# Edge records scattered from the sorted stage's own columns instead of staged copies

**Profile.** The page is one execution under the profiler, slowest core; times in us unless marked ns, Lnnn a source line. Parts: engine busy times, 40 slices in busy tenths (PEclk is TensorE's granted clock), DMA queues, the critical chain, the costliest instruction groups (busy, mean ns, idle before and its releaser), DMA issues. The chain is left out here.

```text
span 9800.5 us, 115897 instructions
## 1 busy us (share of the span) xinstructions
PE 6349.6 (65%) x24306; PEld 4288.7 (44%) x24307; DVE 5504.3 (56%) x10843; ACT 2240.7 (23%) x5461; POOL 5752.6 (59%) x6179
## 2 busy tenths in 40 slices
PE   1899915555325555665777767777488887955553
PEld 0455503443113333443555545555366664433342
DVE  7222205555577777565666666666666665144446
ACT  0111100000000000023555545555233333300001
POOL 0666657777207777204777637777077772077772
PEclk6999957777666888886777777777799999977766
DMA  0333315555203333215555445555344443333331
GB/s 12 110 120 128 122 49 172 156 156 156 87 26 102 102 103 103 73 49 134 150 154 153 129 143 154 152 154 141 96 128 127 127 128 116 144 102 102 103 102 57
DMA packets 627079, 1132.09 MB, mean 116 GB/s; under 512 B 256224, under 2 KB 364741, under 8 KB 607345
## 3 DMA queue, kind: packets, MB, share of 16 engines
q0 software_dynamic: 264640, 663.10, 24.3%
q1 hardware_dynamic: 348049, 456.05, 14.4%
q10 hardware_dynamic: 14112, 9.64, 0.4%
HBM read 926.77 MB, written 201.52 MB: 115 GB/s over the span
## 5 line engine op out<-in xcount | busy, mean ns | idle before, releaser
L1653 POOL DMA_INDIRECT ga_got<-h_table,src_at x1664 | 1692.9, 1017 | 1158.7 <-POOLq L1528 506.9
L1109 PE MATMUL ag_sum<-ag_got,ag_hot 128*128 128x257 f32 (+1 forms) x3328 | 1204.2, 525 | 953.2 <-DVE acc L1150 462.7
L1109 PEld LDWEIGHTS ag_sum<-ag_got,ag_hot 128*128 128x128 f32 x3328 | 830.2, 261 | 1327.1 <-DVE acc L1150 672.7
L1082 POOL DMA_INDIRECT ag_got<-vr_table,ag_at x832 | 809.8, 973 | 673.1 <-ACT ag_at L1093 420.0
L1082 POOL DMA_INDIRECT ag_got<-kr_table,ag_at x832 | 814.2, 979 | 658.3 <-ACT ag_at L1093 405.2
L1790 PE MATMUL ga_ps_sum<-ga_got,ga_hot 128*128 128x264 f32 x3328 | 1129.4, 489 | 59.5 <-DVE ga_got L1865 30.7
L2400 POOL DMA_INDIRECT ml_got<-p_table,ml_at x832 | 820.2, 986 | 477.8 <-ACT ml_at L2411 236.2
L1150 DVE TENSOR_TENSOR acc<-acc,ag_sum 128x257 f32 (+1 forms) x1664 | 701.2, 421 | 710.5 <-PE ag_sum L1109 542.7
L486 POOL DMA_INDIRECT sorted_rows<-sc_row,sc_at x782 | 753.2, 963 | 351.7 <-issue 193.3
L840 POOL DMA_INDIRECT hs_key<-kr_table,hs_at x832 | 794.5, 955 | 265.5 <-issue 237.5
L858 PE MATMUL hs_ps<-acc,hs_hot 128*128 x1664 | 604.4, 527 | 460.6 <-DVE hs_hot L874 460.4
(11 more groups left out here) (398 smaller groups left out, 9738.5 us busy)
## 6 DMA issues: line engine op xcount, KB each, us to landing
ga_place<-place_ext SPq DMA_DIRECT2D x416, 256.0 KB
hs_place<-place_ext SPq DMA_DIRECT2D x208, 256.0 KB, 3.5
kr_table<-acc SPq DMA_DIRECT2D x49, 1024.0 KB, 4.6
vr_table<-acc SPq DMA_DIRECT2D x49, 1024.0 KB, 7.0
kr_table<-rp_p_out SPq DMA_DIRECT2D x49, 1024.0 KB, 3.9
ga_got<-h_table,src_at POOLq DMA_INDIRECT x1664, 2.8
ml_attr<-in_edge_attr SPq DMA_DIRECT2D x832, 32.0 KB
hs_key<-kr_table,hs_at POOLq DMA_INDIRECT x832, 3.1
```

What stands on the lines that cost most here:

```text
L1082: pool.indirect_dma_start(got[:, g, q, 0:table_row], None, table, bass.IndirectOffsetOnAxis(ap=at[:, g, q:q + 1], axis=0)).then_inc(s_got[ ...
L1109: nc.tensor.matmul(p_sum[:, g, q, 0:row], hot[:, way, q, :], got[:, way, q, 0:row], start=True, stop=True).then_inc(s_summed, 1)
L1653: pool.indirect_dma_start(got[:, slot(g) + q, :], None, k.h_table, bass.IndirectOffsetOnAxis(ap=k.src_at[:, s:s + 1], axis=0))\
```

**Timings so far.**

| what | value |
| --- | --- |
| median of 3 runs | 9803.2 us (9793.94 to 9809.7) |
| the profiled execution: time, span | 9802.28 us, 9800.5 us |
| busy over the span: PE, DVE, POOL, ACT | 65%, 56%, 59%, 23% |
| indirect DMAs of the scatter (L486) | 782, starts from 249.5 to 1421.3 us |
| their busy time on POOL, and POOL's idle time just before them | 753.2 us, 351.7 us |
| POOL's copies L480 and L481, 196 of each | 38.5 us, 38.9 us |
| PE busy in 400 to 600 us, and granted clock | 200.00 us of 200, 1.00 |
| PE busy in 1262 to 1423 us; POOL busy in the same stretch | 0.00 us; 113.71 us of 161 |

**Computes.**

```python
k_r = jnp.einsum('nhd,rhde->rnhe', k, rel_att)     # 8 types x 6250 nodes x 256
v_r = jnp.einsum('nhd,rhde->rnhe', v, rel_msg)
key_e = k_r[etype, src]
val_e = v_r[etype, src]
att = (q[dst] * key_e).sum(-1) * rel_pri[etype] / sqrt_dk
seg = dst * r + etype
m = jax.ops.segment_max(att, seg, num_segments=s)
ex = jnp.exp(att - m[seg])
den = jax.ops.segment_sum(ex, seg, num_segments=s)
alpha = ex / den[seg]
hmsg = jax.ops.segment_sum(alpha[..., None] * val_e, seg, num_segments=s)
...
# then two graph-attention layers, an edge MLP with a sum per target, a typed sum per target
x = _layernorm(x + layer(x, ...))
```

**Modification.** The two staging buffers, the two copies, the semaphores of the staging and the loop are gone. The positions are kept as integers (the same SBUF words, read as int32), so VectorE's copy L448 makes the conversion. GpSimd issues each indirect DMA with a column of the positions and a column of the records as its operands. The groups of four columns are written out one after the other in the program, and group g waits for the DMAs of group g - 4 (before: g - 2).

```diff
-    at = sb("at", [P, 2, GW], i32)
-    row = sb("row", [P, 2, GW, 4])
     edge = sb("edge", [1, 4])
-    s_staged, s_edge, s_ends, s_go = sem("staged"), sem("edge"), sem("ends"), sem("go")
-    s_wrote = [sem(f"wrote{g}") for g in range(2)]
-    groups, rest = J // GW, J % GW
+    s_edge, s_ends = sem("edge"), sem("ends")
+    s_wrote = [sem(f"wrote{g}") for g in range(WAYS)]
+    groups = -(-J // GW)
+    columns = lambda g: range(g * GW, min(J, (g + 1) * GW))
...
-        def write(kk, g, turn, n=GW):
-            if after(kk, 2):
-
-                pool.wait_ge(s_wrote[g], turn * (16 * GW))
-            pool.tensor_copy(at[:, g, 0:n], k.position[:, ds(kk * GW, n)])
-            pool.tensor_copy(row[:, g, 0:n, :], k.rows[:, ds(kk * GW, n), :]).then_inc(s_staged, 1)
-
-            pool.wait_ge(s_staged, kk + 1)
-            pool.sem_inc(s_go, 1)
-            for q in range(n):
-                pool.indirect_dma_start(k.sorted_rows, bass.IndirectOffsetOnAxis(ap=at[:, g, q:q + 1], axis=0),
-                                        row[:, g, q, :], None).then_inc(s_wrote[g], 16)
-
-        grouped(pool, groups, write)
-        write(groups, groups % 2, groups // 2, rest)
...
+        for g in range(groups):
+            if g >= WAYS:
+
+                pool.wait_ge(s_wrote[g % WAYS], g // WAYS * (16 * GW))
+            for j in columns(g):
+                pool.indirect_dma_start(k.sorted_rows, bass.IndirectOffsetOnAxis(ap=k.position[:, j:j + 1], axis=0),
+                                        k.rows[:, j, :], None).then_inc(s_wrote[g % WAYS], 16)
+        for w in range(WAYS):
+            pool.wait_ge(s_wrote[w], sum(16 * len(columns(g)) for g in range(w, groups, WAYS)))
...
-        k.position = flat[:, 4 * J:5 * J]
+        k.position = flat[:, 4 * J:5 * J].bitcast(i32)
```

**After the run.** The kernel now needs 1.7% less time.

The changed kernel takes 9639.12 us (median; 9637.46 to 9642.73) against 9803.88 us (9793.94 to 9809.7): 164.8 us less, a ratio of 0.9833 with a 95% interval of 0.9816 to 0.9851. The profiled execution has a span of 9640.9 us.

The account below looks back on a forecast made before the run. GpSimd was taken to bound the stage before, the table stores after: 1260.5 us plus 7 to 10 us landing plus 10 us puts the next stage near 1279 instead of 1433 us, gaining about 154 us: 9650 us, range 9636 to 9678.

Parts of the forecast that it names:

- GpSimd sets the end before, the table stores after: End of the edge-record stage: GpSimd alone sets it before; afterwards the table stores do, next stage near 1279 us, not 1433.
- The pace of a scatter with direct operands: GpSimd's scatters taking columns directly: 0.96 + 0.30 = 1.26 us each, 782 of them ending at about 1234 us.
- The rival: Direct-column scatters issue slower, at 1.71 us like the gathers; scatters end near 1587 us, kernel about 9968 us; slower: chance 0.03.
- 0.84 us of a group is the copies and the wait for them: GpSimd's group of four columns: 5.88 us against 5.04 for four scatters; the rest, 0.84 us, is copies and waiting.
- The 196 groups come to about 165 us: GpSimd's saving over all groups of the stage once the copies and the wait for them are gone: about 165 us.
- The forecast of the last scatter's end, 1234 us: GpSimd's scatters: from a start near 248.5 us, 782 x 1.26 us ends at about 1234 us, 26 us ahead of other engines.
- The end of the stage: the term that was mis-sized: After the other engines' last work at 1260.5 us: store landing, then 10 us to the next stage, near 1279 us.
- The first term: Landing of the last table stores after the other engines' last work at 1260.5 us: 7 to 10 us, making about 1269.
- The second: Passage to the next stage after the stores land: 10 us, kept from the 10.9 us after the last scatter before.

**Why the time came out as forecast, and which reasons were wrong.**

**What made the gain.** The stage that writes the edge records beside the table computation ended with GpSimd's last scatter, 161 us after the other engines' last work on the tables. The change brought that scatter forward from 1422.29 to 1236.52 us, and the next stage starts 163.9 us earlier; the kernel takes 164.8 us less (9803.88 to 9639.12 us). The main cause is that GpSimd, which alone set the end of this stage, no longer stages: the copies, the wait for them, an increment of a semaphore behind that wait, and the rotation of two buffers had made up all but 1 us of the gain. The start of the next stage tells what each part was worth, taken away one after the other:

| what was taken away, in this order | next stage starts (us) | gain (us) | kernel, median (us) |
| --- | --- | --- | --- |
| nothing | 1433.15 | | 9803.88 |
| the loop (written out) | 1432.20 | 0.9 | 9802.4 |
| the separate increment behind the wait for the copies | 1342.09 | 90.1 | 9710.43 |
| the rotation of two buffers (four instead) | 1308.80 | 33.3 | 9675.13 |
| the wait for fresh copies (made one group ahead) | 1283.80 | 25.0 | 9651.85 |
| the copies: the changed kernel | 1269.21 | 14.6 | 9639.12 |

The medians come from four sessions, in which the kernel before took 9800.2 to 9806.6 us. The starts are of one profiled execution each; in four kernels whose stage ends with the table stores they lie between 1268.23 and 1270.50 us, so a gain is good to about 2 us, and the loop's 0.9 us can't be told from nothing. In the row of copies one group ahead the conversion of the positions has moved to VectorE's copy as well.

More than half of the gain, in this order, is one increment of a semaphore that nothing waits for. The copies and the wait for them come last and show 39.6 us of 163.9; on GpSimd itself they are worth 66 us, as the last scatter's end comes forward from 1302.50 to 1236.52 us, but the table stores let only 14.6 of the last 41 us through.

The order matters. The increment costs time only behind the wait for the copies: put back into the changed kernel, which has no copies, it left the time at 9640.11 us. So taking the copies away removes its cost as well, and the 90.1 us belong to the two together. That the rotation of two would cost as much without copies, or with the increment in place, was not measured.

**GpSimd sets the end before, the table stores after: right.** The prediction had the end pass to the table stores. After the change the last scatter ends at 1236.52 us, the last store is issued at 1262.57 us, and the next stage starts at 1269.21 us. With 72 of the 196 groups staged again (copies and wait, but no increment) the last scatter began 23.3 us later and the time stayed, 9642.79 us; with all groups staged in four buffers the stage ended 6.30 us after the last scatter, at 1308.80 us.

**The pace of a scatter with direct operands: right.** 1.26 us was forecast from scatters that follow one another; it is 1.26 us (0.96 busy, 0.30 idle), with no gap. The rival, a pace of 1.71 us as in the gathers that take their columns directly, didn't come. Its 0.70 us of idle time was a mean: in the kernel before, 1576 of the 1664 gathers waited 0.30 us each (480.2 us in all), and one waited 506.9 us for its stage to begin.

**"0.84 us of a group is the copies and the wait for them": right in size, wrong in what it names.** The sum by group was right, 5.88 us against 5.05. But 0.51 us of it was the increment: without it a group took 5.37 us, copies and wait still there. The trace names the copy as what ended the 0.80 us of idle time, and that reading hid the instruction between the wait and the scatter, which the profile doesn't count as busy. The 0.32 us left is the copies and their wait. The forecast didn't suffer from this, since the increment costs nothing without copies.

**"The 196 groups come to about 165 us": too low.** GpSimd gained 185.8 us. The gap of 20 us is in gaps and waits that one regular group doesn't show: six gaps before scatters inside groups, 2.19 to 4.90 us each, 18.3 us in all, of which 16.5 us lie above the usual 0.30; and 3.8 us of waits for the DMAs of two groups back. 195.5 groups x (5.90 - 5.05) + 16.5 + 3.8 gives 186.5 us. The forecast of the last scatter's end, 1234 us, was worked out from the pace and the start, and so left the gaps out as it should; it implied 188 us, 23 us more than 165, and the two should have been held against each other. That the kernel's gain, 164.8 us, is close to this 165 is chance: it is GpSimd's 185.8 us less what the stores didn't let through.

**The end of the stage: the term that was mis-sized.** The prediction added two terms to the other engines' last work at 1260.5 us: 8.5 us for the landing of the last stores, and 10 us up to the next stage, after the 10.9 us that passed in the kernel before from the last scatter's end. That gave 1279 us. Measured: 1269.21 us, 7.1 us after ScalarE's last copy ended at 1262.13 us. The first term was near: SyncE is through with its wait for the last store at 1268.6 us, 6.0 us after issuing it. The second should have been 0.6 us (1268.6 to 1269.21). The 10.9 us of before belong to GpSimd: 1.2 us after its last scatter's end (1422.29 us) its waits for the scatters are over, at 1423.5 us, and most of the rest is an instruction called DRAIN on its sequencer (POOLq), where the stage closes. Before, and after, each with the moment at which SyncE (SPq) comes to the close:

```profile
L508 SPq COMPARE_BRANCH  x1: 38/38/38, 1267.9 to 1267.9; - x1
...
L508 POOLq DRAIN  x1: 9045/9045/9045, 1423.7 to 1423.7; - x1
```
```profile
L497 POOLq DRAIN  x1: 4465/4465/4465, 1241.6 to 1241.6; - x1
...
L497 SPq COMPARE_BRANCH  x1: 38/38/38, 1268.6 to 1268.6; - x1
```

After the change the DRAIN is shorter and over by 1246.1 us, while the stores are still under way. The three kernels with two buffers had 9.04 us of it and 10.8 to 10.9 us from the last scatter to the next stage; the kernels with four had 4.47 us, and 6.30 us where a scatter ended the stage. These 10 us are why the time fell at 9639 us and not at 9650. The trace of the kernel before also had the floor: SyncE came to the close of the stage at 1267.9 us and then waited 164.9 us for GpSimd.

The records of indirect DMAs end before the data are there: GpSimd's wait for the last scatters is over 1.2 us after the last record's end in the kernel before, and 4.9 us after it in the changed one (1236.52 to 1241.4 us), where table stores run at the same time. The Trainium skill says so on the page "Perfetto Trace Analysis", section "DMA Instruction — SWDGE (GPSIMD)": the end shown is that of the descriptors, not of the data. The trace agrees in this, with 1.2 and 4.9 us behind a record of 0.96 us.

**What stays open.** Why two buffers bring the gaps (each about 28 groups from the last) and the longer DRAIN, 9.04 against 4.47 us, wasn't settled. The gaps fall on scatters inside a group, at places where the program has no wait. That both go with the rotation of two is shown, with the copies kept and the increment gone: only the number of buffers and semaphores was changed, the gaps were gone, and the tail was 4.55 us shorter.

**What to carry to other kernels.**

Look at every instruction between a wait and a DMA issue on the engine that sets the end, also at those that the profile doesn't count as busy: here one increment of 17 ns held back the scatters behind it, and that cost more than the copies and the wait beside it, 90 against 66 us of GpSimd's time. When an idle gap is put down to the producer that came last, compare it with the gap where nothing was waited for (0.80 against 0.30 us) and ask what the rest is. And work a saving out twice, by the sum of parts and by the end of the chain; where they differ, something in the trace hasn't been read (here gaps of some us, six in the stage), and what the next engine allows is the smaller bound. Before a tail is carried over to another end of the stage, see which engine it belongs to: here 9 of 10.9 us were GpSimd's own and fell away when the stores set the end.

**What was not expected of the hardware.**

- An increment of a semaphore on GpSimd cost 0.51 us between the wait for its own copies and an indirect DMA (0.79 against 0.28 us), and nothing measurable ahead of indirect DMAs without copies (238.9 against 238.8 us of idle time in 782). Its own record is 17 ns long in both places; without copies the last one ran 10.9 us ahead of its scatter, behind the copies 0.8 us.
- A rotation of two groups of four indirect DMAs showed gaps of 1.4 to 6.9 us, six in 196 groups, and a tail of 10.85 us, 9.04 us of it a DRAIN on GpSimd's sequencer; a rotation of four showed no gaps, and a tail of 6.30 us with a DRAIN of 4.47 us.
